# Statistics of x in groups, and another order of VectorE's first work, in a gated linear attention stage

## The chip, the cores and the metric

The kernel runs on the 8 cores of one Trainium2 chip. Each core computes one of 8 sequences of 1024 tokens on its own; nothing is exchanged. The time of a run is that of the slowest core, in microseconds of the device. Engines are named as in the profile: PE is TensorE, DVE VectorE, ACT ScalarE, POOL GpSimd, SP the queue that issues all the transfers. Instructions of one engine run in the order of the program; between engines a semaphore is waited for.

## The reference, cut to what matters

```python
x = x + attn_a(layernorm(x), ...)     # gated linear attention: the stage of this change
x = x + ffn(layernorm(x), ...)        # weights and activations rounded to 4 bits in blocks of 16
x = x + attn_b(layernorm(x), ...)     # causal softmax attention
x = x + ffn(layernorm(x), ...)

def attn_a(x, wq, wk, wv, wo, wg1, wg2, norm_w):      # 1024 x 256, two heads of 128
    q, k, v = silu(x @ wq), sigmoid(x @ wk), x @ wv
    f = 1 - k
    theta = cumsum(sign(f - 0.5)) * pi
    qr, kr = concat(q * cos(theta), q * sin(theta)), concat(k * cos(theta), k * sin(theta))
    # for each token:  S = S * f + kr v^T ;  o = (qr / 16) S
    out = o * sigmoid(x @ wg1 @ wg2)
    return layernorm(out) * norm_w @ wo
```

`layernorm` subtracts a row's mean and divides by the root of its variance plus 1e-5.

## The kernel before

A sequence is 8 tiles of 128 tokens; x stays in SBUF as `x_all`. The first stage, `gla_phase` (to about 160 us), does the gated linear attention. A tile's scores, which decay with every token, are put together from a diagonal and seven levels of blocks of 1, 2, 4 ... 64 tokens: for a level VectorE multiplies half of the queries by products of the decays (`query_level`, L1126), GpSimd half of the keys (`key_level`, L1366), TensorE multiplies the two (`scores`), and VectorE (`take_level`, L1144) or ScalarE (`take_direct`) puts the result into `att`.

Each engine's program is a row of slots, t = -2 to 9, written out by hand in `slot(t, p)`. Slot t works on four tiles: levels 1 to 8 of tile t ("now"), levels 16 to 64 of tile t - 1 ("late"), the output of tile t - 2 ("last"), and the projections, running sums, angles and first level of tile t + 1 ("nxt"). A level with blocks of L tokens is called level L in the text; `query_level(j, p, i)` makes the queries ready for level 2^i. Buffers hold three tiles.

Two more things run in the slots. The first is the statistics of x. In slot t VectorE takes mean and variance of tile t + 2 (`statistics`, L1061 and L1065). GpSimd adds eps (L1372), raises to the power -0.5 (L1377) and multiplies by minus the mean (L1380), in `minus_root`, so that ScalarE can normalise with a scale and a shift (`normalise`, L1476). The same three steps on GpSimd serve the output's normalisation, after `gate_output` (L1155 to L1160) of tile t - 2. The second is the rounding of the feed-forward weights, held in the memory of `att_QT`, in pieces of 640 columns, `PIECES`: one in each slot from -1 on. VectorE does six steps on it (`weights`, stages 0 to 5: L1188 the largest of each block, L1195, L1202, L1208, L1213 the division, L1222 the exponents), ScalarE two in the next slot (`weights_roundings`, L1491 and L1493), GpSimd an addition (`weights_shift`, L1395) in that slot and a subtraction (`weights_round`, L1401) at the start of the one after, where VectorE scales it back (`weights_rescale`, L1228). VectorE's six steps stand among its other work, each waiting for the one before.

On TensorE some multiplications of the identity with itself (`keep_streaming`, L232) stand ahead of waits, in numbers from the table `IDLE_MATMULS`; their results are not used. SP issues the transfers in this order: identity, tiles 0 and 1 of x, the projections' weights, `gate`, `up`, tiles 2 to 7 of x, `down`, the level masks, and the rest.

## Time and profile before

| | us |
|---|---|
| Median of 3 runs | 535.11 (534.64 to 535.84) |
| The profiled execution, its own time | 535.94 |
| Its span on the slowest core (core 4) | 534.1 |
| Spans of the 8 cores | 531.4 to 534.1 |
| VectorE's first `query` (tile 0), in the span | 14.04 |
| Start of a `query` in slots 1, 2, 3, 4 | 34.85, 50.20, 66.58, 82.83 |

A span runs from the first to the last instruction; 1.8 us of the profiled execution lie around it. The time of a run follows the slowest core. A share of busy time is a mean over five stages with different limits, so the view by stretches and the timelines of single slots are to be read beside it. In a timeline a duration includes what the instruction waits for after it has started. The cores differ by 1.7 us in when the first tiles of x land; from there on their programs run alike.

### The profile page before, as it was taken

To read this page: it belongs to the slowest core of one execution; us is meant where nothing else is said; L and a number is where in the kernel's file an instruction comes from. 1 tells how busy PE (TensorE), PEld (TensorE's weight loads), DVE (VectorE), ACT (ScalarE), POOL (GpSimd) and SP (SyncE) were. 2 spreads that over 40 slices of the span, in tenths; PEclk is the share of its full clock that TensorE was granted. 3 is DMA by queue.
4 is the path that set the end of the run, shared out by engine and by line. 5 is a ranking of instruction groups with operands and counts; after the bars stand their busy time and mean duration, and the time that the engine had idled before them with its cause. 6 is when DMAs were issued, how large, how long until landed. Compare 5 with 4: busy or idle time off the path is not lost.

```text
span 534.1 us, 9450 instructions; the slowest of 8 cores (531.4 to 534.1 us)
## 1 busy us (share of the span) xinstructions
PE 481.5 (90%) x3308; PEld 326.7 (61%) x3308; DVE 408.1 (76%) x885; ACT 253.8 (48%) x584; POOL 258.4 (48%) x342
## 2 busy tenths in 40 slices
PE   3988888888988998998998899999999988999996
PEld 3878777777875755666655745444544326665664
DVE  0899898888586899857378788986778433898965
ACT  2644566664443111235777356666667773111121
POOL 3489999999733766658653004000000120656451
PEclk9999999999999999999999899999999999999999
DMA  7930000000003000000000000000000000000000
GB/s 200 284 84 2 1 1 2 1 1 2 1 1 79 2 1 0 1 2 0 1 0 1 2 2 3 2 2 1 2 1 2 2 2 0 2 10 10 21 10 31
DMA packets 8129, 10.32 MB, mean 19 GB/s; under 512 B 969, under 2 KB 7634, under 8 KB 8018
## 3 DMA queue, kind: packets, MB, share of 16 engines
q1 hardware_dynamic: 8082, 9.71, 6.9%
q8 instruction: 27, 0.44, 0.3%
q14 instruction: 20, 0.16, 0.1%
HBM read 8.60 MB, written 1.05 MB: 18 GB/s over the span
## 4 chain that ended last, share of the span: by engine, by line
PE 51%; DVE 29%; issue 10%; ACT 6%; POOL 4%; DMA 0%; DVEq 0%; ACTq 0%; POOLq 0%
PE att_OT_ps L2392 6%; PE att_ST L2375 6%; PE ffn_shared_ps L778 5%; PE att_MX L1974 5%; PE ffn_up_ps L659 4%; PE ffn_gate_ps L659 3%; DVE att_maxes L2215 2%; PE gla_z_ps L1767 2%; DVE gla_queries L1126 2%; DVE front_xn L218 2%; PE ffn_hT_ps L744 2%; PE ffn_gate_ps L677 2%; DVE ffn_hq L166 2%; DVE ffn_h L114 2%; DVE ffn_hscale L87 1%
## 5 line engine op out<-in xcount | busy, mean ns | idle before, releaser
L2329 ACT ACTIVATE att_PT<-att_ST 128x512 f32<-128x512 f32 (+3 forms) x192 | 83.1, 494 | 31.7 <-PE att_ST L2378 23.1
L2215 DVE TENSOR_REDUCE att_maxes<-att_MX 128x1 f32<-128x512 f32 (+3 forms) x141 | 83.5, 656 | 15.8 <-PE att_MX L1977 9.8
L206 POOL TENSOR_SCALAR front_rstd<-front_mv 128x1 f32<-128x1 f32 x16 | 8.2, 512 | 136.0 <-DVE front_mv L200 135.9
L2375 PE MATMUL att_ST<-att_QT,att_KT 128*128 128x512 bf16 (+3 forms) x192 | 60.7, 329 | 2.7 <-ACT att_PT L2329 2.1
L1974 PE MATMUL att_MX<-att_KT,att_QT 128*128 128x512 bf16 (+3 forms) x176 | 53.5, 331 | 1.0 <-DVE att_maxes L2215 0.6
L778 PE MATMUL ffn_shared_ps<-wdT,ffn_hqT 128*128 128x256 f32 x192 | 48.5, 394 | 1.4 <-ACT ffn_hqT L616 0.9
L1366 POOL TENSOR_TENSOR gla_keys<-gla_keys,gla_prod 128x256 f32<-128x256 f32 x55 | 42.3, 775 | 3.7 <-PE gla_score_ps L1710 2.6
L599 ACT ACTIVATE ffn_silu<-ffn_gate_ps 128x704 f32<-128x704 f32 x16 | 12.1, 757 | 66.1 <-PE ffn_gate_ps L659 60.0
L135 POOL TENSOR_TENSOR ffn_h<-ffn_h,ffn_hmagic 128x704 f32<-128x704 f32 x15 | 25.1, 1676 | 37.5 <-DVE ffn_hmagic L128 37.5
L778 PEld LDWEIGHTS ffn_shared_ps<-wdT,ffn_hqT 128*128 128x128 f32 x192 | 33.8, 189 | 15.2 <-issue 6.4
L659 PE MATMUL ffn_up_ps<-wuT,ffn_xqT 128*128 128x352 f32 x128 | 43.1, 460 | 0.0
L659 PE MATMUL ffn_gate_ps<-wgT,ffn_xqT 128*128 128x352 f32 x128 | 41.7, 469 | 1.1 <-ACT ffn_xqT L622 1.1
L2392 PE MATMUL att_OT_ps<-att_PT,att_V 128*32 128x512 f32 (+3 forms) x384 | 41.0, 498 | 0.4 <-ACT att_PT L2329 0.4
L2375 PEld LDWEIGHTS att_ST<-att_QT,att_KT 128*128 128x128 bf16 x192 | 18.4, 97 | 34.8 <-ACT att_PT L2329 25.8
L1126 DVE TENSOR_TENSOR gla_queries<-gla_queries,gla_prod 128x256 f32<-128x256 f32 x56 | 30.4, 544 | 6.9 <-PE gla_score_ps L1703 4.4
L1709 PE MATMUL gla_score_ps<-gla_queries,gla_keys 128*128 128x64 f32 x160 | 26.5, 285 | 8.1 <-DVE gla_att L1144 4.7
L659 PEld LDWEIGHTS ffn_gate_ps<-wgT,ffn_xqT 128*128 128x128 f32 x128 | 23.4, 190 | 15.5 <-issue 2.6
L1709 PEld LDWEIGHTS gla_score_ps<-gla_queries,gla_keys 128*128 128x128 f32 x160 | 23.1, 190 | 12.6 <-DVE gla_att L1144 9.3
L659 PEld LDWEIGHTS ffn_up_ps<-wuT,ffn_xqT 128*128 128x128 f32 x128 | 23.1, 190 | 10.1
L1974 PEld LDWEIGHTS att_MX<-att_KT,att_QT 128*128 128x128 bf16 x176 | 17.1, 97 | 18.4 <-DVE att_maxes L2215 12.4
L2378 PE MATMUL att_ST<-att_w_mask_k,ident_b 128*128 128x128 bf16 x128 | 27.6, 219 | 0.0
L337 DVE TENSOR_TENSOR ffn_h<-ffn_up_ps,ffn_silu 128x704 f32<-128x704 f32 x16 | 14.3, 892 | 16.3 <-PE ffn_up_ps L659 10.8
(277 smaller groups left out, 1221.2 us busy)
## 6 DMA issues: line engine op xcount, KB each, us to landing
att_KT<-const_fills SPq DMA_DIRECT2D x1, 1024.0 KB, 13.5
att_QT<-const_fills SPq DMA_DIRECT2D x1, 1024.0 KB, 7.8
out<-x_all SPq DMA_DIRECT2D x8, 128.0 KB, 1.7
x_all<-x SPq DMA_DIRECT2D x1, 768.0 KB, 10.0
att_QT<-L_ffn_w_down SPq DMA_DIRECT2D x1, 704.0 KB, 10.5
att_QT<-L_ffn_w_gate SPq DMA_DIRECT2D x1, 640.0 KB, 7.3
att_QT<-L_ffn_w_up SPq DMA_DIRECT2D x1, 640.0 KB, 9.0
gla_mask<-const_level_masks SPq DMA_DIRECT2D x1, 448.0 KB, 9.6
```

Source lines behind the costliest of these rows:

```text
L135: self.nc.gpsimd.tensor_tensor(q.data[:, p, :], q.data[:, p, :], q.magic[:, p, :], ALU.add).then_inc(self.done[q.name + "_shifted"], 1)
L659: last = nc.tensor.matmul(out[:, a, 0:HALF], xqT[:, p, k, :], wT[:, k, a * HALF:(a + 1) * HALF], start=k == 0, stop=k == KD - 1)
L778: last = nc.tensor.matmul(down_ps, hqT[0:rows, 1 - p, k, :], wdT[0:rows, k, :], start=k == 0, stop=k == HK - 1)
L1126: V.tensor_tensor(second, second, for_both(product_pairs(p, i - 1)[:, :, 0], L), ALU.mult).then_inc(done["qs%d" % i], 1)
L1366: G.tensor_tensor(first, first, for_both(product_pairs(p, i - 1)[:, :, 1], L), ALU.mult).then_inc(done["ks%d" % i], 1)
L1709: mm(out, cosines(keys, p)[:, s], halves(cosines(queries, p)[:, s], L)[:, :, 1, :], start=True, stop=False)
L1974: last = nc.tensor.matmul(out[:, n, :], attention["QT"][:, qh, h, at:at + P], attention["KT"][:, h, k_first:k_first + keys], start=True, s ...
L2215: VE.tensor_reduce(unit_maxima(maxes, u), unit_part(MX[:, u % UNIT_RING, :], u), AX.X, ALU.max).then_inc(done["unit_max"], 1)
L2329: A(PT[:, m % 2, hh, cs:QHALF], ST[:, (GROUP * m + hh) % SCORE_RING, cs:QHALF], ACT.Exp, scale=SCALE_B).then_inc(done["exp"], 1)
L2375: last = mm(ST[:, n % SCORE_RING, cs:QHALF], KT[:, h, kt * P:(kt + 1) * P], QT[:, qh, h, cs:QHALF], start=True, stop=not diag)
L2378: last = mm(ST[:, n % SCORE_RING, cs:cs + P], ident_b[:, :], w["mask_k"][:, :], start=False, stop=True)
L2392: last = mm(OT_ps[hh * 32:(hh + 1) * 32, cs:QHALF], V[:, kt, at:at + VCOLS], PT[:, m % 2, hh, cs:QHALF], start=kt == 0, stop=kt == HALF_TI ...
```

## The change

For the statistics of x, `mv`, `rstd` and `shift` hold all 8 tiles. The groups are tiles 0 and 1, tiles 2 and 3, tiles 4 to 7. VectorE takes the statistics of a group, then negates the means and adds eps to the variances with two operations on the whole group (`group_moments`); GpSimd raises to the power -0.5 and multiplies, one operation each for a group (`inverse_deviations`). For the outputs VectorE negates and adds eps, GpSimd makes only the root, and ScalarE multiplies the shift by it.

On VectorE slots -2 to 0 are replaced by `opening()`, in which the weights' stages stand in two blocks. Tiles 4 and 5 have their statistics there, tiles 6 and 7 in slot 1. On GpSimd and ScalarE the steps on the first piece of weights move to the end of slot 0, behind `key_starts` of tile 1. On TensorE the multiplications ahead of tile 1's transposition go from 14 to 2, and 6 are added in slot 2, between the diagonal and level 16. Tiles 2 to 7 of x are now transferred ahead of `up`.

```diff
--- before.py
+++ after.py
@@ -836,10 +836,14 @@
 
 DEEP = 3
 
-IDLE_MATMULS = {(-1, "x"): 14, (0, "v"): 4, (0, "level 2"): 3, (0, "x"): 3, (0, "level 4"): 3,
-                (1, "level 2"): 6, (1, "level 64"): 7, (1, "level 4"): 3, (2, "level 2"): 5, (2, "level 64"): 9,
+IDLE_MATMULS = {(-1, "x"): 2, (0, "v"): 4, (0, "level 2"): 3, (0, "x"): 3, (0, "level 4"): 3,
+                (1, "level 2"): 6, (1, "level 64"): 7, (1, "level 4"): 3, (2, "level 16"): 6, (2, "level 2"): 5, (2, "level 64"): 9,
                 (CHUNKS - 2, "level 8"): 9, (CHUNKS - 1, "level 8"): 5, (CHUNKS, "output"): 5,
                 (CHUNKS + 1, "output"): 12, (CHUNKS + 1, "out"): 3}
+
+
+STATISTICS_TILES = {0: (4, 5), 1: (6, 7)}
+STATISTICS_GROUPS = ((0, 2), (2, 4), (4, CHUNKS))
 
 
 
...
@@ -1060,9 +1064,15 @@
                     dve.wait_ge(loads["x"][j], 16)
                 V.bn_stats(stats[:, p, :], x[:, j, :]).then_inc(done["stats"], 1)
                 dve.wait_ge(done["stats"], j + 1)
-                if j >= DEEP:
-                    dve.wait_ge(done["xn"], j - DEEP + 1)
-                V.bn_aggr(mv[:, p, :], stats[:, p, :]).then_inc(done["moments"], 1)
+                V.bn_aggr(mv[:, j, :], stats[:, p, :]).then_inc(done["moments"], 1)
+
+            def group_moments(n):
+
+                first, end = STATISTICS_GROUPS[n]
+                dve.wait_ge(done["moments"], end)
+                V.tensor_scalar(shift[:, first:end], mv[:, first:end, 0], -1.0, None, ALU.mult)
+                V.tensor_scalar(rstd[:, first:end], mv[:, first:end, 1], EPS, None,
+                                ALU.add).then_inc(done["var_eps"], 1)
 
             def query(j, p):
 
@@ -1158,6 +1168,9 @@
                 V.bn_stats(ostats[:, p, :], o[:, p, :]).then_inc(done["ostats"], 1)
                 dve.wait_ge(done["ostats"], j + 1)
                 V.bn_aggr(omv[:, p, :], ostats[:, p, :]).then_inc(done["omoments"], 1)
+                dve.wait_ge(done["omoments"], j + 1)
+                V.tensor_scalar(oshift[:, p, :], omv[:, p, 0:1], -1.0, None, ALU.mult)
+                V.tensor_scalar(orstd[:, p, :], omv[:, p, 1:2], EPS, None, ALU.add).then_inc(done["ovar_eps"], 1)
 
             def split_bias():
 
@@ -1272,8 +1285,10 @@
                 if late:
                     query_level(t - 1, p_late, 5)
                     take_level(t - 1, p_late, 4)
-                if there(t + 2):
-                    statistics(t + 2, (p + 2) % DEEP)
+                for j in STATISTICS_TILES.get(t, ()):
+                    statistics(j, j % DEEP)
+                if t == 1:
+                    group_moments(2)
                 if t > tiles:
                     gate_output(t - 2, p_last)
                 next_front(t, "normalise", 0, 1)
@@ -1317,8 +1332,46 @@
                     query_starts(t + 1, p_next)
                     query_level(t + 1, p_next, 0)
 
+            def opening():
+
+                statistics(0, 0)
+                statistics(1, 1)
+                group_moments(0)
+                query(0, 0)
+                running_sums(0, 0)
+                decays(0, 0)
+                for n in range(3):
+                    deltas(0, 0, n)
+                query_starts(0, 0)
+                query_level(0, 0, 0)
+                statistics(2, 2)
+                statistics(3, 0)
+                group_moments(1)
+                take_diagonal(0, 0)
+                query(1, 1)
+                running_sums(1, 1)
+                query_level(0, 0, 1)
+                take_level(0, 0, 0)
+                decays(1, 1)
+                for n in range(len(WEIGHT_STAGES)):
+                    weights(-1, n)
+                for j in STATISTICS_TILES[0]:
+                    statistics(j, j % DEEP)
+                query_level(0, 0, 2)
+                take_level(0, 0, 1)
+                for n in range(3):
+                    deltas(1, 1, n)
+                for n in range(len(WEIGHT_STAGES)):
+                    weights(0, n)
+                query_level(0, 0, 3)
+                take_level(0, 0, 2)
+                query_starts(1, 1)
+                query_level(1, 1, 0)
+
             dve.wait_ge(loads["ident"], 16)
-            in_slots(slot, -2, tiles + 2, DEEP)
+            opening()
+            for t in range(1, tiles + 2):
+                slot(t, t % DEEP)
             dve.wait_ge(loads["masks"], 2 * 16)
             for n, name in enumerate(("mask_q", "mask_k")):
                 V.tensor_copy(attention["w"][name][:], loads["score_masks"][:, n, :])
@@ -1366,27 +1419,23 @@
                 G.tensor_tensor(first, first, for_both(product_pairs(p, i - 1)[:, :, 1], L),
                                 ALU.mult).then_inc(done["ks%d" % i], 1)
 
-            def minus_root(j, p, name, spread, out, shift, moments):
-
-                pool.wait_ge(done[moments], j + 1)
-                G.tensor_scalar(out[:, p, :], spread[:, p, 1:2], EPS, None,
-                                ALU.add).then_inc(done["%s_steps" % name], 1)
-                pool.wait_ge(done["%s_steps" % name], 2 * j + 1)
-                if j == 0:
+            def inverse_deviations(n):
+
+                first, end = STATISTICS_GROUPS[n]
+                pool.wait_ge(done["var_eps"], n + 1)
+                if n == 0:
                     pool.wait_ge(done["made"], MADE)
-                G.tensor_tensor(out[:, p, :], out[:, p, :], minus_half[:, :],
-                                ALU.pow).then_inc(done["%s_steps" % name], 1)
-                pool.wait_ge(done["%s_steps" % name], 2 * j + 2)
-                G.tensor_scalar(shift[:, p, :], spread[:, p, 0:1], out[:, p, :], -1.0, ALU.mult,
-                                ALU.mult).then_inc(done[name], 1)
-
-            def inverse_deviation(j, p):
-
-                minus_root(j, p, "rstd", mv, rstd, shift, "moments")
+                G.tensor_tensor(rstd[:, first:end], rstd[:, first:end],
+                                minus_half[:, :].to_broadcast([P, end - first]), ALU.pow).then_inc(done["root"], 1)
+                pool.wait_ge(done["root"], n + 1)
+                G.tensor_tensor(shift[:, first:end], shift[:, first:end], rstd[:, first:end],
+                                ALU.mult).then_inc(done["rstd"], 1)
 
             def inverse_output_deviation(j, p):
 
-                minus_root(j, p, "orstd", omv, orstd, oshift, "omoments")
+                pool.wait_ge(done["ovar_eps"], j + 1)
+                G.tensor_tensor(orstd[:, p, :], orstd[:, p, :], minus_half[:, :],
+                                ALU.pow).then_inc(done["orstd"], 1)
 
             def weights_shift(n):
 
...
@@ -1427,14 +1477,15 @@
                     key_level(t - 1, p_late, 5)
                 if now:
                     key_level(t, p, 1)
-                if there(t + 2):
-                    inverse_deviation(t + 2, (p + 2) % DEEP)
+                if t == 1:
+                    inverse_deviations(2)
                 if now:
                     key_products(t, p, 3)
                 if late:
                     key_level(t - 1, p_late, 6)
-                for n in PIECES.get(t - 1, ()):
-                    weights_shift(n)
+                if t != 0:
+                    for n in PIECES.get(t - 1, ()):
+                        weights_shift(n)
                 if now:
                     key_products(t, p, 4)
                     key_level(t, p, 2)
@@ -1450,6 +1501,11 @@
                     key_products(t, p, 7)
                 if nxt:
                     key_starts(t + 1, p_next)
+                if t == -1:
+                    inverse_deviations(1)
+                if t == 0:
+                    for n in PIECES[-1]:
+                        weights_shift(n)
                 if 0 <= t - tiles < front.READY:
                     front.x_rows.round_all(pool, t - tiles)
 
@@ -1470,15 +1526,17 @@
 
             def normalise(j, p):
 
-                act.wait_ge(done["rstd"], j + 1)
+                act.wait_ge(done["rstd"], 1 + [first <= j < end for first, end in STATISTICS_GROUPS].index(True))
                 if j >= DEEP:
                     act.wait_ge(done["x_turned"], j - DEEP + 1)
-                A(xn[:, p, :], x[:, j, :], ACT.Identity, bias=shift[:, p, :],
-                  scale=rstd[:, p, :]).then_inc(done["xn"], 1)
+                A(xn[:, p, :], x[:, j, :], ACT.Identity, bias=shift[:, j:j + 1],
+                  scale=rstd[:, j:j + 1]).then_inc(done["xn"], 1)
 
             def normalise_output(j, p):
 
                 act.wait_ge(done["orstd"], j + 1)
+                A(oshift[:, p, :], oshift[:, p, :], ACT.Copy, scale=orstd[:, p, :]).then_inc(done["oshift"], 1)
+                act.wait_ge(done["oshift"], j + 1)
                 A(o[:, p, :], o[:, p, :], ACT.Identity, bias=oshift[:, p, :],
                   scale=orstd[:, p, :]).then_inc(done["on"], 1)
 
...
@@ -1629,6 +1691,9 @@
                     normed_out(t + 2, (p + 2) % DEEP)
                 if nxt:
                     output_gate(t + 1, p_next)
+                if t == 0:
+                    for n in PIECES[-1]:
+                        weights_roundings(n)
                 if late:
                     take_direct(t - 1, p_late, 6)
                 if last:
...
@@ -1824,6 +1889,7 @@
                 before, after = TURN_GROUPS.get(t, ([], []))
                 if now:
                     diagonal(t, p)
+                idle(t, "level 16")
                 if late:
                     scores(t - 1, p_late, 4)
                 if now:
@@ -2565,7 +2631,7 @@
                                 (rows[0:tail, (t * HK + HK - 1) * D:(t + 1) * HK * D], m[full:INNER, :], rows_loaded[n])]
             weight_rows += [(rows[:, 2 * HK * D:].rearrange("p (r k) -> p r k", k=INNER), by_rows(f["down"]),
                              rows_loaded["down"])]
-            weight_rows.insert(4, (x[:, 2:BATCH * CHUNKS, :], by_tile[:, 2:BATCH * CHUNKS, :], x_loaded[2]))
+            weight_rows.insert(2, (x[:, 2:BATCH * CHUNKS, :], by_tile[:, 2:BATCH * CHUNKS, :], x_loaded[2]))
             later = [(dst, src, gla_loaded[use]) for dst, src, use in gla_loads[5:]]
             later += [(masks[:, i, :], consts[n], masks_loaded) for i, n in enumerate(("mask_q", "mask_k"))]
             later += [(dst, src, att_loaded) for dst, src in att_loads]
```

On VectorE, in slots -1 and 0 from the first query of tile 0 on, the order before was this (the names: `gla_mv` mean and variance, `gla_q_start` and `gla_queries` the queries, `gla_turn` the running sums, `gla_prod` the decays, `att_QT` the weights):

```order
L1072 SCALAR_TENSOR_TENSOR gla_q_start<-gla_z_ps,gla_sig 128x256
L1188 TENSOR_REDUCE att_QT<-att_QT 128x40
L1195 TENSOR_SCALAR att_QT<-att_QT 128x40
L1061 BN_STATS gla_stats<-x_all 128x6
L1065 BN_AGGR gla_mv<-gla_stats 128x2
L1202 RECIPROCAL att_QT<-att_QT 128x40
L1085 SCALAR_TENSOR_TENSOR gla_turn<-gla_sign,gla_turns,gla_ones 128x128 x2
L1208 TENSOR_SCALAR att_QT<-att_QT 128x40
L1213 TENSOR_TENSOR att_QT<-att_QT 128x640
L1222 TENSOR_SCALAR att_QT<-att_QT 128x640
L1096 TENSOR_TENSOR gla_prod<-gla_flip,gla_f 128x256
L1103 SCALAR_TENSOR_TENSOR gla_delta<-gla_turn,gla_delta 128x256 x3
```

And now:

```order
L1082 SCALAR_TENSOR_TENSOR gla_q_start<-gla_z_ps,gla_sig 128x256
L1095 SCALAR_TENSOR_TENSOR gla_turn<-gla_sign,gla_turns,gla_ones 128x128 x2
L1106 TENSOR_TENSOR gla_prod<-gla_flip,gla_f 128x256
L1113 SCALAR_TENSOR_TENSOR gla_delta<-gla_turn,gla_delta 128x256 x3
L1119 TENSOR_TENSOR gla_q_start<-gla_q_start,gla_delta 128x256
L1129 TENSOR_TENSOR gla_queries<-gla_q_start,gla_prod 128x512
...
L1106 TENSOR_TENSOR gla_prod<-gla_flip,gla_f 128x256
L1201 TENSOR_REDUCE att_QT<-att_QT 128x40
L1208 TENSOR_SCALAR att_QT<-att_QT 128x40
L1215 RECIPROCAL att_QT<-att_QT 128x40
L1221 TENSOR_SCALAR att_QT<-att_QT 128x40
L1226 TENSOR_TENSOR att_QT<-att_QT 128x640
```

The six operations on `att_QT` that stood between the first query (L1072) and the deltas (L1103) of tile 0 now follow as one block (L1201 to L1235) behind tile 1's decays (L1106), and the first level of tile 0's queries (L1129) comes ahead of all of them.

On GpSimd, slot 0 and the start of slot 1 before, from the key starts of tile 0 on:

```order
L1358 TENSOR_TENSOR gla_keys<-gla_keys,gla_delta 128x256
L1349 TENSOR_TENSOR gla_prod<-gla_prod 128x128
L1349 TENSOR_TENSOR gla_prod<-gla_prod 128x64
L1366 TENSOR_TENSOR gla_keys<-gla_keys,gla_prod 128x256
L1372 TENSOR_SCALAR gla_rstd<-gla_mv 128x1
L1377 TENSOR_TENSOR gla_rstd<-gla_rstd,minus_half 128x1
L1380 TENSOR_SCALAR gla_shift<-gla_mv,gla_rstd 128x1
L1349 TENSOR_TENSOR gla_prod<-gla_prod 128x32
L1395 TENSOR_TENSOR att_QT<-att_QT 128x640
L1349 TENSOR_TENSOR gla_prod<-gla_prod 128x16
L1366 TENSOR_TENSOR gla_keys<-gla_keys,gla_prod 128x128x2
L1349 TENSOR_TENSOR gla_prod<-gla_prod 128x8
```

And now:

```order
L1411 TENSOR_TENSOR gla_keys<-gla_keys,gla_delta 128x256
L1428 TENSOR_TENSOR gla_rstd<-gla_rstd,minus_half 128x2
L1431 TENSOR_TENSOR gla_shift<-gla_shift,gla_rstd 128x2
L1402 TENSOR_TENSOR gla_prod<-gla_prod 128x128
L1402 TENSOR_TENSOR gla_prod<-gla_prod 128x64
L1419 TENSOR_TENSOR gla_keys<-gla_keys,gla_prod 128x256
...
L1402 TENSOR_TENSOR gla_prod<-gla_prod 128x2
L1411 TENSOR_TENSOR gla_keys<-gla_keys,gla_delta 128x256
L1444 TENSOR_TENSOR att_QT<-att_QT 128x640
L1419 TENSOR_TENSOR gla_keys<-gla_keys,gla_prod 128x32x8
L1450 TENSOR_TENSOR att_QT<-att_QT 128x640
```

The three steps of tile 2's statistics are now two for tiles 2 and 3 and stand ahead of tile 0's products; the addition on the weights (L1395, now L1444) has moved from the middle of the slot to behind tile 1's key starts (L1411).

On TensorE, at the start of slot 2, between the diagonal (L1679 and L1680, now L1744 and L1745) and level 16 of tile 1, before:

```order
L1680 MATMUL gla_bank<-gla_q_start,gla_keys 128x128
L1679 MATMUL gla_bank<-gla_q_start,gla_keys 128x128
L1680 MATMUL gla_bank<-gla_q_start,gla_keys 128x128
L1709 MATMUL gla_score_ps<-gla_queries,gla_keys 128x64
L1710 MATMUL gla_score_ps<-gla_queries,gla_keys 128x64
```

And now:

```order
L1745 MATMUL gla_bank<-gla_q_start,gla_keys 128x128
L1744 MATMUL gla_bank<-gla_q_start,gla_keys 128x128
L1745 MATMUL gla_bank<-gla_q_start,gla_keys 128x128
L232 MATMUL gla_u_ps<-ident 128x128 x6
L1774 MATMUL gla_score_ps<-gla_queries,gla_keys 128x64
L1775 MATMUL gla_score_ps<-gla_queries,gla_keys 128x64
```

Six multiplications of the identity, into `gla_u_ps`, have come in between the two.

## Rows read from the trace of the kernel before

**Rows 1.** The page's head and its busy times with their shares
```profile
span 534.1 us, 9450 instructions; the slowest of 8 cores (531.4 to 534.1 us)
...
PE 481.5 (90%) x3308; PEld 326.7 (61%) x3308; DVE 408.1 (76%) x885; ACT 253.8 (48%) x584; POOL 258.4 (48%) x342
```

**Rows 2.** Stretches: length; busy us of PE, PEld, DVE, ACT, POOL (instructions); PEclk, DMA, GB/s
```profile
34.80:50.20 15.40, 13.51 (x119) 12.06 (x119) 15.30 (x32) 5.96 (x18) 14.62 (x21) 1.00 0.01 2
66.60:82.80 16.20, 13.70 (x120) 12.10 (x120) 14.71 (x34) 10.17 (x30) 15.50 (x24) 1.00 0.01 2
```

**Rows 3.** The chain that ended last, slot 3: start, us, what
```profile
73.23 1.78 issue
...
77.46 0.43 PE gla_score_ps L1709 x2
```

**Rows 4.** Timeline, VectorE, slot 3: start, us, engine, line, operation, [idle before]
```profile
66.58 0.43 DVE L1072 SCALAR_TENSOR_TENSOR gla_q_start<-gla_z_ps,gla_sig 128x256 f32<-128x256 f32 x1 [1.35 <-ACT gla_sig L1513]
...
68.60 0.42 DVE L1061 BATCH_NORM_STATS2 gla_stats<-x_all 128x6 f32<-128x256 f32 x1
...
69.16 0.37 DVE L1202 RECIPROCAL att_QT<-att_QT 128x40 f32<-128x40 f32 x1
69.44 1.24 DVE L1085 TENSOR_TENSOR_SCAN gla_turn<-gla_sign,gla_turn,gla_ones 128x128 f32<-128x128 f32 x2
...
73.01 2.07 DVE L1228 TENSOR_TENSOR att_QT<-att_QT 128x640 f32<-128x640 f32 x1
...
76.98 0.42 DVE L1144 COPY_PREDICATED gla_att<-gla_mask,gla_score_ps 128x128 f32<-128x128 int32 x1
...
82.83 0.42 DVE L1072 SCALAR_TENSOR_TENSOR gla_q_start<-gla_z_ps,gla_sig 128x256 f32<-128x256 f32 x1 [1.35 <-ACT gla_sig L1513]
```

**Rows 5.** Timeline, GpSimd, slot 3
```profile
68.60 1.42 POOL L1366 TENSOR_TENSOR gla_keys<-gla_keys,gla_prod 128x256 f32<-128x256 f32 x2
70.11 0.22 POOL L1372 TENSOR_SCALAR gla_rstd<-gla_mv 128x1 f32<-128x1 f32 x1
...
72.87 1.53 POOL L1395 TENSOR_TENSOR att_QT<-att_QT 128x640 f32<-128x640 f32 x1
```

**Rows 6.** Timeline, TensorE, slot 3: level 2, and the last before level 4
```profile
71.50 0.44 PE L1709 MATMUL gla_score_ps<-gla_queries,gla_keys 128*128 128x64 f32 x2 [0.97 <-DVE gla_att L1144]
...
76.48 0.60 PE L1786 MATMUL gla_bank<-gla_w_g,gla_g 128*128 128x256 f32 x2
```

**Rows 7.** Timeline, VectorE, opening (slots -1 and 0)
```profile
14.04 0.42 DVE L1072 SCALAR_TENSOR_TENSOR gla_q_start<-gla_z_ps,gla_sig 128x256 f32<-128x256 f32 x1 [7.76 <-ACT gla_sig L1513]
...
16.16 0.76 DVE L1085 TENSOR_TENSOR_SCAN gla_turn<-gla_sign,gla_turns,gla_ones 128x128 f32<-128x128 f32 x2
...
17.03 0.85 DVE L1213 TENSOR_TENSOR att_QT<-att_QT 128x640 f32<-128x640 f32 x1
17.91 0.49 DVE L1222 TENSOR_SCALAR att_QT<-att_QT 128x640 int32<-128x640 int32 x1
...
20.48 1.10 DVE L1119 TENSOR_TENSOR gla_queries<-gla_q_start,gla_prod 128x512 f32<-128x512 f32 x1
...
27.59 1.77 DVE L1126 TENSOR_TENSOR gla_queries<-gla_queries,gla_prod 128x256 f32<-128x256 f32 x1
...
33.87 0.86 DVE L1126 TENSOR_TENSOR gla_queries<-gla_queries,gla_prod 128x256 f32<-128x256 f32 x1
```

**Rows 8.** Timeline, GpSimd, opening
```profile
16.34 0.57 POOL L1377 TENSOR_TENSOR gla_rstd<-gla_rstd,minus_half 128x1 f32<-128x1 f32 x1
```

**Rows 9.** Timeline, TensorE, multiplications that only keep it busy, slots -1 and 2
```profile
14.47 3.29 PE L232 MATMUL gla_bank<-ident 128*128 128x128 f32 x28
...
54.26 1.38 PE L232 MATMUL gla_u_ps<-ident 128*128 128x128 f32 x10
```

**Rows 10.** Timeline, GpSimd, slot 6: from the first step of a root to the next level
```profile
123.40 0.28 POOL L1372 TENSOR_SCALAR gla_orstd<-gla_omv 128x1 f32<-128x1 f32 x1
...
124.95 0.83 POOL L1366 TENSOR_TENSOR gla_keys<-gla_keys,gla_prod 128x256 f32<-128x256 f32 x1
```


## What the change will do, predicted before its run

> **What bounds the kernel now.** I read the page first: a span of 534.1 us, TensorE busy for 90% of it and VectorE for 76% [rows 1]. Those are averages over five stages, and the change touches one, the first, up to about 160 us. So the second view is the table by stretches. In slot 1 VectorE is busy for 15.30 of 15.40 us; in slot 3, which stands for slots 2 to 5, for 14.71 of 16.20, and GpSimd for 15.50 [rows 2]. The third view is the chain that ended last. In slot 3 it lies on VectorE, with 1.78 us of "issue" in the middle, until TensorE starts level 4 at 77.46 [rows 3]. What the "issue" is, the timelines show: VectorE's rescaling of a weight piece starts at 73.01 and takes 2.07 us, while GpSimd's addition on the next piece runs from 72.87 for 1.53 [rows 4, 5]. The two engines do not run such operations at once; one waits. The scan shows the same: 1.24 us beside two key levels in slot 3 and 0.76 in the opening [rows 4, 5, 7].
>
> A period of slot 3 is 82.83 - 66.58 = 16.25 us [rows 4]. It has two parts: 10.88 us from a `query` to the start of level 4 on TensorE (66.58 to 77.46) [rows 3, 4], where VectorE works without a gap, and 5.37 us through TensorE (level 4, the projections of a later tile, level 8) and ScalarE (the sigmoids), at whose end VectorE has idled for 1.35 us [rows 4]. Only what shortens the first part shortens a period.
>
> **Statistics of x, part by part.** A tile's statistics cost VectorE 69.16 - 68.60 = 0.56 us, inside the first part of a period [rows 4]. Slots 2 to 5 lose one each; the opening gets two more and slot 1 one, and tile 1's move to a time in which VectorE idled (7.76 us before 14.04 [rows 7]). So of all this moving only 0.56 us is saved outright, and the rest is moved within an engine that is full on both sides. Three groups of two small operations are new; each I put at 0.25 us, from the 0.22 of GpSimd's like operation plus the wait for the aggregation [rows 5]. Tile 0 now waits for tile 1's statistics, which takes 0.56 and the small pair, less the step that GpSimd no longer does (0.22 and its wait): its chain starts 0.5 us later.
>
> **The opening.** I replayed it from the durations of the rows, from the first `query` at 14.04 to the last level-16 query of tile 0 at 33.87, which is 19.83 us before [rows 7]. After, the first `query` is at 14.04 + 0.5 = 14.54. The scan waits for the signs, the deltas for ScalarE's angles: nothing of weights fills those gaps, and `query_level(0, 0, 0)` ends near 19.7, 1.9 us earlier than before (20.48 + 1.10 [rows 7]). TensorE has tile 1's projection done near 19.9 and diagonal and level 1 near 21.1, so VectorE is not stopped there. But the weights that had filled the gaps follow in one block. A step that needs the one before it starts 0.03 us after its end (17.03 + 0.85 = 17.88, then 17.91 [rows 7]); one that does not starts about 0.1 before it. With five such steps a piece costs 0.55 us more in one block than interleaved, twice 1.1. Four statistics lie in this stretch where two did: +1.12. The group pair: +0.25. The later start: +0.5. The gaps without work, 0.87, against 0.73 of waiting before: +0.1. Collisions: one 256-column level took 1.77 us at 27.59 against the 0.42 of one alone [rows 7], 1.35 lost to GpSimd's addition on a piece. That addition moves to the end of slot 0, where it meets the second block of weights, so about 1.1 comes back; with smaller overlaps I take 2.75 after for some 3.3 before, -0.55. The sum is 1.1 + 1.12 + 0.25 + 0.5 + 0.1 - 0.55 = +2.5; I take **+2.3 us**, as some of the stall hides in collisions, with ends +1.2 and +2.8. Of this, 1.12 is work that later slots no longer have.
>
> Slot 1 gets one statistics more (0.56) and the last group (0.25); GpSimd's three small steps become two, but the scan no longer starts behind two key levels (1.24 against 0.76 [rows 4, 7]) and loses about 0.5 less. **+0.1** there, ends -0.3 and +0.6.
>
> **TensorE in slot 2.** Six more streams of the identity stand between diagonal and level 16. Ten rows of such streams took 1.38 us [rows 9]; six streams are twelve rows, about 1.6. Part lies in a wait for VectorE that was there, and some 0.6 to 0.9 us push level 4 later. I set that against what slot 2 would otherwise gain: **0** for slot 2, ends -0.4 and +0.4. The twelve removed in slot -1 (28 rows of 3.29 us become four [rows 9]) had stood in a wait and free nothing.
>
> **Slots 3 to 5.** VectorE loses 0.56 and gets two small operations and the wait for the output's aggregation, 0.27: 0.29 us net. The rest hangs on phase. GpSimd loses four small steps in a slot and starts each key level when TensorE has it ready, some 0.9 us earlier, so the two key levels that hold up the scan are done sooner. The addition on the weights waits for ScalarE, whose start follows the scan, so the collision with the rescaling stays but moves forward by as much. By that replay level 4 is ready 0.5 to 0.9 us sooner. The cap is TensorE: from level 2 (71.50) to the end of the gate projection (77.08) it works nearly without a gap, 5.58 us, and level 4 stands behind it [rows 6]; it is 0.38 us ahead now, plus 0.55 by which level 2 moves. I take 0.7 for each of the three, **-2.1 us**, ends -0.9 and -2.8.
>
> **Slot 6 and the end.** In slot 6 the chain lies on GpSimd. An output tile's root takes 124.95 - 123.40 = 1.55 us up to the next key level [rows 10]; with the root alone some 0.65 remain. **-0.9**, ends -0.4 and -1.3; the later slots are bound by TensorE. The last tile's root stands before ScalarE with nothing to hide it; two steps of 0.2 to 0.3 us leave GpSimd [rows 10] and a short one comes to ScalarE: **-0.3**. ScalarE's added eight operations otherwise lie in its idle time (busy 10.17 of 16.20 [rows 2]). The transfer of x that is now ahead of `up` costs nothing: tiles 2 to 7 are first read near 19.7, and `up` only after that.
>
> **A rule beside it.** The row first: GpSimd's root of 128x1 ran from 16.34 for 0.57 us, inside VectorE's scan, which took the same 0.76 us as when nothing is beside it [rows 7, 8]. So I charge the small steps nothing on VectorE. The Trainium skill, page "SBUF — State Buffer", section "Who interferes with whom", has it that an operation of VectorE with two SBUF inputs and one of GpSimd exclude each other for their whole length. By that rule taking away four small steps in a slot frees VectorE as well, which is the first rival; for operations of 640 columns the trace agrees with it, for those of one column it doesn't.
>
> **The sum.** +2.3 + 0.1 + 0 - 2.1 - 0.9 - 0.3 = -0.9 us. The profiled execution took 535.94 us (1.8 around its span), the median of the runs is 535.11; taken from the latter, **534.2 us**.
>
> **Rivals.** (1) The small steps did hold VectorE up, and slots 3 to 5 reach TensorE's cap: 3 x 0.93 = -2.8, slot 6 -1.3, the opening only +1.2: with +0.1 and -0.3 the sum is -3.1, **532.0 us**. For it speaks that GpSimd is busy 15.50 of 16.20; against it the root inside the scan. (2) The other side: the block of weights in slot 0 costs its full +2.5 and is not paid back, because in slots 3 to 5 the phase falls badly: GpSimd's key levels again reach the scan, and only the 0.29 us net is gained. 2.5 + 0.1 - 0.9 - 0.4 (slot 6's low end) - 0.3 = +1.0; with slot 1 at its upper end +1.5, **536.4 us**. It decides against the change once the gain of a slot is below 0.4 us. (3) TensorE falls to the lower of its two levels of clock in slot -1, where it was kept streaming for 3.29 us [rows 9] and now waits for a gate. A row of 128 columns takes 3.29 / 28 = 0.117 us at the upper level; tile 1's projection has sixteen, and at half the clock they take up to 1.9 us more. VectorE, which had some work left, stands still for some 1.4 of it, and the time is 534.2 + 1.4 = 535.6 us, no change. (4) The change does not bring what it says, as VectorE would still meet weights first: the new program's order rules it out, so no chance goes to it.
>
> **How the numbers follow.** The forecast has 0.42, rival 1 0.30, rival 2 0.18, rival 3 0.10. What a measurement of this kernel can tell from no change is 0.2%, 1.07 us, so 534.04 is the border to faster and 536.18 to slower. Of the forecast 0.16 lies below 534.04, 0.21 within, 0.05 above; rival 1 is all faster but for 0.01; rival 3 has 0.08 within and 0.02 above; rival 2 has 0.03 within and 0.15 above. Together faster 0.45, same 0.33, slower 0.22. The range runs from 531.5 (rival 1 and a half more) to 536.8 (rival 2 and a little); the forecast's own is 533.0 to 535.4.
>
> **What would show it.** The first level of tile 0's queries ends 1.9 us earlier; the level-16 query of tile 0 starts 2.3 later; slots 3 to 5 have periods of 15.5 to 15.6 us; slot 2 still takes about 16.4. The rescaling still takes over 1.5 us. It is wrong if the periods stay at 16.2, or if the opening keeps its lead of 1.9 us through slot 0.

## The result, and the profile after

| | before | after |
|---|---|---|
| time, median (range) | 535.36 us (534.64 to 536.96, and two of 552.47 and 590.64) | 536.77 us (536.32 to 536.90) |
| ratio to before | | 1.0024, 95% interval 1.0014 to 1.0034 |
| profiled execution, its span | 535.94, 534.1 | 536.9, 535.1 |
| mean granted clock of TensorE, by core | 0.997 to 1.0 | 0.984 to 0.993 |

Slower by 0.24%, that is 1.3 us, where the prediction had 0.9 us faster. Executions that took some per cent longer, with cores at a lower clock, such as the two named in the table, are left out of this ratio and of all ratios and median spans below. Head and busy times of the page of the changed kernel:
```profile
span 535.1 us, 9418 instructions; the slowest of 8 cores (532.5 to 535.1 us)
...
PE 482.6 (90%) x3296; PEld 329.6 (62%) x3296; DVE 414.5 (77%) x907; ACT 255.5 (48%) x592; POOL 244.4 (46%) x308
```
Against [rows 1] GpSimd works 14.0 us less and VectorE 6.4 us more. Shares do not say where the time went; landmarks do. The table cuts each core's timeline at VectorE's first statistics, at its `query` instructions (one a slot), at the split of the biases and at the feed-forward's first activation, and gives the median of the eight cores of a profiled execution, in us. The last column is the median of the whole; as each column has a median of its own, the differences of the columns add up to 1.1 and not to 1.34.

| | first `query` | slots -1, 0 | slot 1 | slot 2 | slots 3 to 5 | slot 6 to biases | to next stage | the rest | whole |
|---|---|---|---|---|---|---|---|---|---|
| before | 8.41 | 20.81 | 15.35 | 16.38 | 48.78 | 33.68 | 14.93 | 369.09 | 527.49 |
| after | 8.93 | 22.89 | 16.87 | 15.87 | 46.62 | 33.04 | 14.75 | 369.56 | 528.83 |
| difference | +0.52 | +2.08 | +1.52 | -0.51 | -2.16 | -0.64 | -0.18 | +0.47 | +1.34 |
| predicted | +0.5 | +1.8 | +0.1 | 0 | -2.1 | -0.9 | -0.3 | 0 | -0.9 |

Slot 3 on VectorE (core 6, as all rows of after in this section), which answers to [rows 4], then the addition on the weights on GpSimd, which answers to [rows 5], and the start of level 4 on TensorE, which answers to [rows 3]:
```profile
70.55 0.42 DVE L1082 SCALAR_TENSOR_TENSOR gla_q_start<-gla_z_ps,gla_sig 128x256 f32<-128x256 f32 x1 [0.31 <-ACT gla_sig L1571]
...
72.97 1.29 DVE L1095 TENSOR_TENSOR_SCAN gla_turn<-gla_sign,gla_turn,gla_ones 128x128 f32<-128x128 f32 x2
...
74.83 1.01 DVE L1226 TENSOR_TENSOR att_QT<-att_QT 128x640 f32<-128x640 f32 x1
...
77.01 1.50 DVE L1241 TENSOR_TENSOR att_QT<-att_QT 128x640 f32<-128x640 f32 x1
...
86.09 0.42 DVE L1082 SCALAR_TENSOR_TENSOR gla_q_start<-gla_z_ps,gla_sig 128x256 f32<-128x256 f32 x1 [0.32 <-ACT gla_sig L1571]
```
```profile
76.28 1.54 POOL L1444 TENSOR_TENSOR att_QT<-att_QT 128x640 f32<-128x640 f32 x1 [1.13 <-ACT att_QT L1551]
```
```profile
80.88 0.43 PE L1774 MATMUL gla_score_ps<-gla_queries,gla_keys 128*128 128x64 f32 x2 [0.21 <-DVE gla_att L1154]
```
The period is 15.54 us where it was 16.25, the rescaling takes 1.50 in place of 2.07, and VectorE's idle time at the slot's end is 0.31 in place of 1.35. Level 4 starts 10.33 us after the `query` in place of 10.88.

The opening on VectorE, which answers to [rows 7]: first `query`, level 1 of tile 0's queries, and the second slot's division of weights.
```profile
14.33 0.42 DVE L1082 SCALAR_TENSOR_TENSOR gla_q_start<-gla_z_ps,gla_sig 128x256 f32<-128x256 f32 x1 [7.49 <-ACT gla_sig L1571]
...
18.36 1.10 DVE L1129 TENSOR_TENSOR gla_queries<-gla_q_start,gla_prod 128x512 f32<-128x512 f32 x1
...
32.48 2.10 DVE L1226 TENSOR_TENSOR att_QT<-att_QT 128x640 f32<-128x640 f32 x1
```
Level 1 ends 5.13 us after the first `query`; before it was 20.48 + 1.10 - 14.04 = 7.54 [rows 7]. What TensorE does meanwhile: levels 4 and 8 of tile 0 and tile 2's projection between them, then core 6 by stretches.
```profile
29.26 0.69 PE L1774 MATMUL gla_score_ps<-gla_queries,gla_keys 128*128 128x64 f32 x2 [2.66 <-DVE gla_att L1154]
...
30.34 3.76 PE L1832 MATMUL gla_z_ps<-gla_xnT,gla_w_qk 128*128 128x128 f32 x16
35.70 0.69 PE L1774 MATMUL gla_score_ps<-gla_queries,gla_keys 128*128 128x64 f32 x2 [1.59 <-DVE gla_att L1154]
```
```profile
28.50:42.30 13.80, 11.45 (x52) 10.62 (x53) 13.11 (x32) 2.90 (x7) 8.20 (x12) 0.52 0.21 45
```
TensorE stood idle for 2.66 us, waiting for VectorE, which was at the block of weights, and for most of the next 14 us it has 0.5 of its clock, 1.2 GHz in place of 2.4; the projection takes 3.76 us where the same sixteen rows take 2.03 in slot 3, at the full clock. All eight cores show it, for 7 to 14 us each; before, only one did, briefly.

Slot 1 on GpSimd, VectorE and TensorE of the changed kernel:
```profile
41.98 1.02 POOL L1428 TENSOR_TENSOR gla_rstd<-gla_rstd,minus_half 128x4 f32<-128x4 f32 x1 [0.17 <-DVE gla_rstd L1074]
43.08 0.27 POOL L1431 TENSOR_TENSOR gla_shift<-gla_shift,gla_rstd 128x4 f32<-128x4 f32 x1
43.31 0.23 POOL L1402 TENSOR_TENSOR gla_prod<-gla_prod 128x32 f32<-128x32 f32 x1
43.51 3.41 POOL L1419 TENSOR_TENSOR gla_keys<-gla_keys,gla_prod 128x256 f32<-128x256 f32 x1
46.88 1.72 POOL L1444 TENSOR_TENSOR att_QT<-att_QT 128x640 f32<-128x640 f32 x1
```
```profile
43.44 0.86 DVE L1226 TENSOR_TENSOR att_QT<-att_QT 128x640 f32<-128x640 f32 x1
44.22 0.81 DVE L1241 TENSOR_TENSOR att_QT<-att_QT 128x640 f32<-128x640 f32 x1
44.95 0.42 DVE L1136 TENSOR_TENSOR gla_queries<-gla_queries,gla_prod 128x256 f32<-128x256 f32 x1
45.29 0.48 DVE L1235 TENSOR_SCALAR att_QT<-att_QT 128x640 int32<-128x640 int32 x1
45.69 0.42 DVE L1106 TENSOR_TENSOR gla_prod<-gla_flip,gla_f 128x256 f32<-128x256 f32 x1
...
46.36 0.43 DVE L1154 COPY_PREDICATED gla_att<-gla_mask,gla_score_ps 128x128 f32<-128x128 int32 x1
46.59 0.60 DVE L1113 SCALAR_TENSOR_TENSOR gla_delta<-gla_turn,gla_delta 128x256 f32<-128x256 f32 x1
47.60 1.28 DVE L1136 TENSOR_TENSOR gla_queries<-gla_queries,gla_prod 128x256 f32<-128x256 f32 x1 [0.40 <-PE gla_score_ps L1768]
```
```profile
49.98 0.29 PE L1774 MATMUL gla_score_ps<-gla_queries,gla_keys 128*128 128x64 f32 x1 [0.94 <-POOL gla_keys L1419]
```
And the same place before, on GpSimd and VectorE of the same core:
```profile
38.38 0.99 POOL L1380 TENSOR_SCALAR gla_shift<-gla_mv,gla_rstd 128x1 f32<-128x1 f32 x1
39.33 0.82 POOL L1349 TENSOR_TENSOR gla_prod<-gla_prod 128x32 f32<-128x32 f32 x1
40.12 0.80 POOL L1366 TENSOR_TENSOR gla_keys<-gla_keys,gla_prod 128x256 f32<-128x256 f32 x1
```
```profile
40.36 0.90 DVE L1222 TENSOR_SCALAR att_QT<-att_QT 128x640 int32<-128x640 int32 x1
41.18 1.76 DVE L1096 TENSOR_TENSOR gla_prod<-gla_flip,gla_f 128x256 f32<-128x256 f32 x1
```
Before, VectorE's run (division, rescaling, query level) fell on GpSimd's small steps, and the key level of 64 got through in 0.80 us; it was VectorE that was held up behind it, 0.90 and 1.76 us for operations that now take 0.48 and 0.42. Now the root of four tiles stands ahead of the key level, and the key level meets the run: 3.41 us, to 46.92, when VectorE's copy out of PSUM (L1154) has just ended and its own wait for TensorE is 0.3 us away. The keys for level 4 then come late, and TensorE waits 0.94 us for GpSimd. That was the picture; whether it is also the cause is what the runs had to tell.

### The profile page after: what moved, and what is told of

Same layout as the page of the kernel before. It is cut to its first block, busy times and chain, and to the rows that moved or that the text cites. A ratio compares the mean times of both kernels' runs of the same rounds, so it can differ in the third digit from the quotient of the medians.

```text
span 535.1 us, 9418 instructions; the slowest of 8 cores (532.5 to 535.1 us)
## 1 busy us (share of the span) xinstructions
PE 482.6 (90%) x3296; PEld 329.6 (62%) x3296; DVE 414.5 (77%) x907; ACT 255.5 (48%) x592; POOL 244.4 (46%) x308
## 3 DMA queue, kind: packets, MB, share of 16 engines
HBM read 8.60 MB, written 1.05 MB: 18 GB/s over the span
## 4 chain that ended last, share of the span: by engine, by line
PE 52%; DVE 28%; issue 7%; ACT 5%; POOL 4%; DMA 2%; SPq 2%; DVEq 0%; ACTq 0%
PE att_OT_ps L2458 6%; PE att_ST L2441 5%; PE ffn_shared_ps L778 5%; PE att_MX L2040 5%; PE ffn_up_ps L659 4%; DVE att_maxes L2281 3%; PE ffn_gate_ps L659 3%; DMA gla_mask<-const_level_masks 2%; PE gla_score_ps L1774 2%; DVE front_xn L218 2%; PE ffn_hT_ps L744 2%; PE gla_z_ps L1832 2%; PE ffn_gate_ps L677 2%; DVE ffn_hq L166 2%; POOL gla_keys L1419 2%
## 5 line engine op out<-in xcount | busy, mean ns | idle before, releaser
L1419 POOL TENSOR_TENSOR gla_keys<-gla_keys,gla_prod 128x256 f32<-128x256 f32 x55 | 49.6, 906 | 16.5 <-PE gla_score_ps L1775 12.6
L1774 PE MATMUL gla_score_ps<-gla_queries,gla_keys 128*128 128x64 f32 x160 | 28.4, 299 | 10.9 <-DVE gla_att L1154 7.3
L1774 PEld LDWEIGHTS gla_score_ps<-gla_queries,gla_keys 128*128 128x128 f32 x160 | 25.0, 203 | 15.0 <-DVE gla_att L1154 9.7
L2040 PEld LDWEIGHTS att_MX<-att_KT,att_QT 128*128 128x128 bf16 x176 | 17.1, 97 | 18.5 <-DVE att_maxes L2281 12.2
L337 DVE TENSOR_TENSOR ffn_h<-ffn_up_ps,ffn_silu 128x704 f32<-128x704 f32 x16 | 14.3, 891 | 16.3 <-PE ffn_up_ps L659 10.8
```

Of the source, the lines that this page charges most:

```text
L1419: G.tensor_tensor(first, first, for_both(product_pairs(p, i - 1)[:, :, 1], L), ALU.mult).then_inc(done["ks%d" % i], 1)
L1774: mm(out, cosines(keys, p)[:, s], halves(cosines(queries, p)[:, s], L)[:, :, 1, :], start=True, stop=False)
L2040: last = nc.tensor.matmul(out[:, n, :], attention["QT"][:, qh, h, at:at + P], attention["KT"][:, h, k_first:k_first + keys], start=True, s ...
```

## Experiments

Two theories of the loss in slot 1 stood against each other at first: P, GpSimd's key level of 64 kept waiting, and C, TensorE's clock. Two more came up on the way: G, the group's root is in the wrong place, and W, VectorE's own work is paid in full wherever it stands. Beside the ratio stands the median span over all cores and executions, since the time itself is that of the slowest core; for before it is 532.7 us (532.7, 532.7 and 532.8 on the three chips of these runs), for after 533.9. "Fillers" are the multiplications of the identity on TensorE.

| run | ratio to before (95%) | median span | slots -1, 0 | slot 1 | slot 2 | slots 3 to 5 |
|---|---|---|---|---|---|---|
| e1_stream | 1.0007 (0.9998 to 1.0016) | 533.5 | 23.15 | 16.43 | 15.85 | 46.62 |
| e2_keys_first | 1.0029 (1.0017 to 1.0040) | 534.2 | 23.19 | 17.07 | 15.77 | 46.62 |
| e3_old_opening | 0.9989 (0.9979 to 1.0000) | 532.5 | 21.84 | 16.68 | 15.85 | 46.62 |
| e4_output_alone | 0.9974 (0.9964 to 0.9984) | 531.3 | 20.82 | 15.35 | 16.21 | 47.78 |
| e5_stream_late_root | 1.0015 (1.0006 to 1.0024) | 533.1 | 22.94 | 15.84 | 16.04 | 46.62 |
| e6_old_opening_late_root | 0.9998 (0.9989 to 1.0007) | 532.35 | 21.68 | 16.46 | 16.38 | 46.62 |
| e7_spread_roots | 1.0011 (1.0002 to 1.0020) | 532.55 | 20.84 | 15.63 | 16.18 | 47.54 |
| e8_roots_alone | 0.9977 (0.9968 to 0.9986) | 531.0 | 21.04 | 15.67 | 16.03 | 47.38 |
| e9_roots_later | 0.9967 (0.9955 to 0.9979) | 530.6 | 20.81 | 15.35 | 16.03 | 47.39 |
| e10_no_filler | 1.0045 (1.0033 to 1.0057) | 533.9 | 22.90 | 16.96 | 15.63 | 46.62 |
| e11_two_tiles_later | 1.0038 (1.0026 to 1.0050) | 533.75 | 22.93 | 15.69 | 16.45 | 46.75 |
| e12_changed_again | 1.0025 (1.0012 to 1.0037) | 534.1 | 23.09 | 16.95 | 15.85 | 46.62 |

### TensorE kept at its clock

Nine and eleven more fillers stand ahead of levels 4 and 8 in slot 0:

```
-  ... (0, "x"): 3, (0, "level 4"): 3,
+  ... (0, "x"): 3, (0, "level 4"): 12, (0, "level 8"): 11,
```


> The changed kernel, with nine more filler matmuls ahead of the level-4 products of slot 0 and eleven ahead of its level-8 products, so that TensorE does not stand idle there (2.66 and 1.6 us on core 6) and its clock should stay at 2.4 GHz up to slot 1. Theory P (the long loss of slot 1 is GpSimd's key level of 64, kept waiting while VectorE runs two-input operations back to back; 3.41 us on core 6): that key level stands behind the root of the group of four on GpSimd, which waits for VectorE and not for TensorE, so it still starts about when VectorE's divide starts; slot 1 stays at 16.2 to 17 us and only some 0.3 to 0.7 us go (the waits for slower products at the end of slot 0): 536.2 to 536.6. Theory C (TensorE at 1.2 GHz for 7 to 14 us is what loses slot 1): slot 1 falls to 15.9 us or less and the time by 1.2 to 1.8 us: 535.0 to 535.6.

Theory C falls for slot 1. On core 2 the clock is whole from slot 0 on, and yet the key level takes as long as ever (stretches of slots 0 and 1, then GpSimd):
```profile
26.00:36.00 10.00, 8.32 (x74) 7.93 (x73) 9.59 (x22) 4.27 (x10) 3.40 (x5) 1.00 0.53 115
37.36:53.79 16.43, 13.71 (x122) 12.41 (x123) 14.08 (x37) 5.51 (x16) 16.00 (x20) 1.00 0.01 2
```
```profile
42.61 3.40 POOL L1419 TENSOR_TENSOR gla_keys<-gla_keys,gla_prod 128x256 f32<-128x256 f32 x1
```
Six other cores still have 3 to 7 us of the low clock in slot 0 or 1; seven of the eight have slot 1 at 16.42 to 16.43. What the slot is made of, the second stretch tells: VectorE is busy for 14.08 us of 16.43, where before it was for 15.30 of 15.40 [rows 2]. So it does not work longer, it waits: over the cores (medians) it is idle for 2.35 us of slot 1, and was for 0.10 before. It waits for TensorE, and TensorE for GpSimd, for the long key level itself at level 64 and again for keys at level 4 (core 2):
```profile
46.16 0.30 PE L1767 MATMUL gla_score_ps<-gla_queries,gla_keys 128*64 128x64 f32 x2 [0.97 <-POOL gla_keys L1419]
...
49.08 0.41 PE L1774 MATMUL gla_score_ps<-gla_queries,gla_keys 128*128 128x64 f32 x2 [0.95 <-POOL gla_keys L1419]
```
Both numbers of theory P came, 16.43 and 536.39 us. Slot 1 falls by 0.44 us only, the median span by 0.4 to 0.6: that much is the clock's, less what the fillers cost (slots -1 and 0 are 0.26 longer). It is no price per us of low clock: two cores of the change have 7 us of it from 37 us on and a slot 1 of 16.15 and 16.22, shorter than here. The ratios of this run and of the change (1.0007 against 1.0024) say up to 0.9 us, with intervals that overlap a little.

### The key level let through

```
+                if t == 1:
+                    dve.wait_ge(done["ks6"], 1)
                 weights(t, 4)
```


> The changed kernel, with one wait more: in slot 1 VectorE does not start the divide of the weights before GpSimd has finished the key level of 64 of tile 0. Theory P (that key level is kept waiting by VectorE's run): it takes 0.8 us instead of 2.7 to 3.4, VectorE loses 0.8 us by the wait and has it back from the waits at levels 4, 8 and 16 that follow (2.2 us on core 6): slot 1 15.5 to 16.0 us, total 535.6 to 536.2. Theory C (TensorE's clock loses it): the wait is only added: slot 1 0.5 to 0.8 us longer, total 537.2 to 537.6.

VectorE waits for the key level of 64 before the division. The key level now takes 0.62 us, as P wanted, and nothing is won: slot 1 is 17.07 us, and the time of 537.3 us lies in theory C's range, though slot 1 grew by 0.1 to 0.2 and not by C's 0.5 to 0.8. GpSimd's next operation, the addition on the weights, meets VectorE's next query level, and now it is VectorE that stands:
```profile
43.31 2.21 POOL L1446 TENSOR_TENSOR att_QT<-att_QT 128x640 f32<-128x640 f32 x1 [0.78 <-ACT att_QT L1553]
```
```profile
42.57 0.82 DVE L1226 TENSOR_TENSOR att_QT<-att_QT 128x640 f32<-128x640 f32 x1 [0.51 <-POOL gla_keys L1421]
43.31 0.82 DVE L1241 TENSOR_TENSOR att_QT<-att_QT 128x640 f32<-128x640 f32 x1
44.05 1.76 DVE L1136 TENSOR_TENSOR gla_queries<-gla_queries,gla_prod 128x256 f32<-128x256 f32 x1
```
VectorE's idle time in slot 1 falls from 2.35 us to 0.72 and its busy time rises from 14.1 to 16.3 (medians over the cores). So the long key level is not a price that a wait can save: take one collision away with it, and the wait and the next collision take its place.

### The opening undone; the output's part alone

In e3 the opening alone is undone: `opening()` is replaced by the slots as before, the weights of slot 0 go back to their places on GpSimd and ScalarE, 14 fillers stand before x. The groups stay.
```
-STATISTICS_TILES = {0: (4, 5), 1: (6, 7)}
+STATISTICS_TILES = {-2: (0, 1), 0: (2, 3, 4, 5), 1: (6, 7)}
```


> The changed kernel with the opening alone undone: the instructions of all engines in slots -2 to 0 stand as in the kernel before (weights between the levels, 14 filler matmuls ahead of the turn of x), while the statistics of x stay in groups (tiles 0 and 1 in slot -2, 2 to 5 in slot 0, 6 and 7 in slot 1), GpSimd makes roots alone, and the fillers of slot 2 stay. If the opening's order is what costs (weights in blocks, TensorE's idle stretches, slot 1 as a consequence): slot 1 15.4 to 15.9 us, clock full, slots 3 to 5 at 15.5, the opening 1.5 to 2 us longer than before for three more tiles' statistics, total 533.6 to 534.8. If the groups cost it (root of four tiles on GpSimd ahead of the key level in slot 1): slot 1 stays at 16.3 to 17 us and the total at 536 or more.

In the total neither side of it came, 535.45 us; slot 1 is where the groups' side had it, 16.42 us on cores 0 to 3, whose clock is whole (16.9 to 17.1 on the others, with 3.4 us of the low clock in slot 0), where the opening's theory wanted 15.9 or less. VectorE idles for 2.35 to 2.36 us of it on all eight. So slot 1's loss does not come from the opening, and the opening's order costs 533.5 - 532.5 = 1.0 us beside it (e1 against e3), or 1.4 to 1.6 with the clock it loses.

e4 is the kernel before with the lines of the output's deviation alone.


> The kernel before with the output's part of the change alone: VectorE makes the negative mean and adds epsilon, GpSimd makes the root alone, ScalarE multiplies the shift; the statistics of x, the opening and the fillers are those of before. If the output's deviation carries the shorter period of slots 3 to 5 (16.26 before, 15.54 with the whole change): 15.5 to 15.8 us there and 16.0 in slot 2, total 533.2 to 534.0. If the statistics of x carry it (their three GpSimd steps and VectorE's 0.55 us a slot are gone from slots 2 to 5): the period stays at 16.1 to 16.3, total 535.0 to 535.6.

534.3 us: the output's part alone makes the kernel 0.26% faster. Slots 3 to 5 take 15.93 us each, 0.33 less than before, between the two expectations; the rest of the way to 15.54 belongs to the statistics of x.

### The group's root moved; the tiles spread

In e5 and e6 `inverse_deviations(2)` stands at the end of GpSimd's slot 1; e5 is otherwise e1, e6 is e3.

> The changed kernel with the fillers of e1_stream in slot 0, and with GpSimd's root of the group of tiles 4 to 7 (1.02 and 0.27 us) at the end of its slot 1 in place of ahead of the key level of 64. Theory G (the root stands in that key level's way, so that it starts together with VectorE's run of two-input operations and takes 3.41 us): the key level starts 1.5 us earlier and takes 0.6 to 0.9 us, slot 1 falls from 16.43 us to 15.9 or less, total 535.3 to 535.8. Theory W (slot 1 pays for VectorE's own added work, 0.57 us for a second tile's statistics and 0.33 us for the group's two small operations, over 15.35 us before: 16.25): slot 1 stays at 16.1 to 16.4, total 536.1 to 536.4.

> The kernel of e3_old_opening (opening undone, statistics in groups, roots alone) with the root of the group of tiles 4 to 7 at the end of GpSimd's slot 1. Theory G: slot 1 15.3 to 15.9 us in place of 16.4, total 534.4 to 534.9. Theory W: slot 1 16.1 to 16.4, total 535.2 to 535.5.

G holds for the key level: 0.62 us on core 2 of e5, slot 1 falls from 16.43 to 15.84, and VectorE's idle time in it from 2.35 us to 0.54. But the addition on the weights then waits 2.67 us for ScalarE and meets VectorE's run in its turn, and slot 2 gets 0.2 us longer, in e6 0.5 (where slot 1 is at 15.7 to 16.7, by core):
```profile
41.03 0.62 POOL L1419 TENSOR_TENSOR gla_keys<-gla_keys,gla_prod 128x256 f32<-128x256 f32 x1
44.31 1.86 POOL L1444 TENSOR_TENSOR att_QT<-att_QT 128x640 f32<-128x640 f32 x1 [2.67 <-ACT att_QT L1549]
```
Neither time is below its neighbour's. G had e5's slot 1 and missed both totals; W had e6's total and nearly e5's (536.46 against 536.4 at most), and missed both slots. The place of the root is worth 0.4 us of median span at most.

e7 is e3 with `{-2: (0, 1), 0: (2, 3), 1: (4,), 2: (5,), 3: (6,), 4: (7,)}`, a group and a late root for each of the last four tiles.

> The kernel of e3_old_opening, with tiles 4 to 7 no longer taken ahead as a group: one tile's statistics each in slots 1 to 4, its two small operations on VectorE behind them, and its root alone at the end of GpSimd's slot. If VectorE's work that is taken ahead is what slots 0 and 1 pay for (W): slot 0 about 1.1 us shorter than in e3, slot 1 15.4 to 15.8 us, slots 3 and 4 15.7 to 16.0 in place of 15.54, slot 5 at 15.54; total 534.2 to 534.9. If it is GpSimd's root of four tiles alone (G), slots 3 and 4 stay at 15.6 and slot 0 keeps its length: 534.6 to 535.

Slot by slot W has it right: slots -1 and 0 get 1.0 us shorter than in e3, slot 1 is at 15.63, slots 3 and 4 at 15.93, and the stretches add up to 0.8 us less; slot 5 is 15.67 where it had 15.54. The total does not show it: 536.32 us, outside both ranges, and a median span equal to e3's. Three of the eight cores of the profiled run have a slot 4 of 17.41 us at a clock of 0.90, where the others have 15.93 at 1.00; I take that to be the difference, without a run that tries it.

### Roots alone, and only where it pays

e8 is the kernel before with roots alone on GpSimd, for x and for the outputs, one tile at a time as before. VectorE's part for x:
```
 in statistics(j, p), behind bn_aggr
+                dve.wait_ge(done["moments"], j + 1)
+                V.tensor_scalar(shift[:, p, :], mv[:, p, 0:1], -1.0, None, ALU.mult)
+                V.tensor_scalar(rstd[:, p, :], mv[:, p, 1:2], EPS, None, ALU.add).then_inc(done["var_eps"], 1)
```


> The kernel of e4_output_alone (before with the output's part) with the same division of work for the statistics of x, in the places and one tile at a time as before: VectorE makes the negative mean and adds epsilon, GpSimd makes the root and multiplies the shift, no step is taken ahead. W: VectorE's 0.3 us a slot are paid in slots -1 to 1, where it hardly idles (slot 1 15.6 to 15.7), while slots 3 to 5 fall from 15.93 to 15.7 to 15.85 since two of GpSimd's steps less are kept out by VectorE: total 534.0 to 534.6. If only the moving of statistics out of the slots gives anything, slots 3 to 5 stay at 15.9 to 16.2: total 534.6 to 535.6.

W's numbers: slot 1 15.67, that is 0.32 for two small operations, slots 3 to 5 at 15.79, 534.1 us. Nothing is taken ahead here, and the kernel is 1.5 us of median span faster than e3, which differs by the groups, by what they take ahead, and besides by the six fillers of slot 2 and the order of the transfers. By stretches that is 0.66 at the first `query` (8.25 against 8.91), 0.80 in slots -1 and 0, 1.01 in slot 1, less 0.94 that e3 has back in slots 2 to 5.

e9 keeps GpSimd's three steps for tiles 0 to 3 (`if j < 4: minus_root(...)`), and leaves out VectorE's two for them.

> The kernel of e8_roots_alone, in which tiles 0 to 3 keep GpSimd's three steps of before, and VectorE takes the small operations only from tile 4, that is from slot 2 on. Theory W (in slots 0 and 1 every operation of VectorE is paid in full, in slots 2 to 5 hardly): slot 0 at 12.55 us and slot 1 at 15.35 as before, slot 2 16.0, slots 3 to 5 15.8: 0.6 to 0.9 us under e8, total 533.2 to 533.7, which would be under both kernels. If GpSimd's three steps cost as much in slots 0 and 1 as VectorE's two: as e8, 534.1.

533.43 us, 0.33% below before (0.21 to 0.45), 0.6% below the change: faster than both. Slots 1, 2 and 3 of it on core 6, which answer to [rows 2]:
```profile
34.10:49.45 15.35, 13.46 (x119) 12.01 (x119) 15.25 (x32) 5.93 (x17) 14.57 (x21) 1.00 0.01 2
49.45:65.47 16.02, 14.81 (x136) 13.63 (x137) 15.47 (x39) 8.95 (x26) 14.89 (x21) 1.00 0.00 1
65.47:81.27 15.80, 13.61 (x121) 12.17 (x121) 15.24 (x38) 10.41 (x31) 14.66 (x21) 1.00 0.01 2
```
VectorE is busy for 15.25 of 15.35 us in slot 1, where anything added shows at once, and idles for 0.55 us in the others.

### The fillers, and two tiles later

e10 is the change without `(2, "level 16"): 6`. e11 is e1 with tiles 6 and 7 as a group of their own in slot 2.

> The changed kernel without its six filler matmuls ahead of level 16 in slot 2. If they do what slot 2 gains (16.38 before, 15.86 with the change): slot 2 16.2 or longer, or TensorE at the lower clock in slot 2 or 3, total 537.0 to 538. If the gain is that of the steps taken off GpSimd and VectorE, slot 2 stays at 15.7 to 15.9: total 536.6 to 536.9.

Slot 2 takes 15.63 us without them, with the clock whole: they earn nothing and cost 0.2. The time of 537.89 us points the other way, but no stretch of its trace is longer than in e12 by more than 0.1 us at the median, and the median span is the same; its slowest core had slot 0 at 18.1. I leave the total open.

> The kernel of e1_stream (the change, with TensorE kept streaming in slot 0), with the statistics of tiles 6 and 7 in slot 2 in place of slot 1 as a group of their own, whose root stands at the end of GpSimd's slot 2; slot 1 keeps the group of tiles 4 and 5 (root of two tiles, about 0.7 us in place of 1.02). Theory W: slot 1 falls by the two tiles' 1.1 us, to 15.2 to 15.6 us, slot 2 grows by 0.6 to 1.1 us, total 535.4 to 536.2. If slot 1 is held by GpSimd's root ahead of the key level of 64 and not by VectorE's work: slot 1 stays over 16.1, total 536.8 or more.

Slot 1 -0.74, slot 2 +0.60, slots 3 to 5 +0.13: nothing is won, and W in its first form (slots from 2 on hardly pay) falls as well. Slot 1 ends at 15.69, just over W's 15.6, with VectorE idle for 0.07 us on six of the cores: there its own work fills the slot. In a pair, with its group's operations, two tiles cost about 0.37 us each in either place; one at a time, slots 3 and 4 pay 0.25 (e8) to 0.39 (e7) for a tile. The total of 537.22 lies over e1's by more than the slots; four of its cores show the stretch from biases to the next stage at 15.88 us in place of 14.75, with TensorE at a low clock. Core 1 of e11, and core 2, which has none of it:
```profile
152.00:156.00 4.00, 4.00 (x21) 3.50 (x21) 3.85 (x6) 1.22 (x3) 0.00 (x0) 0.64 0.00 0
```
```profile
152.00:156.00 4.00, 4.00 (x29) 3.47 (x29) 3.85 (x6) 2.18 (x4) 0.00 (x0) 1.00 0.00 0
```
Such a stretch appears on one to four cores in eight of the fourteen profiled executions here, and costs the core 1.1 us; what sets it off was not tried.

> The changed kernel once more, beside the others on this chip: 536.3 to 537.0, slot 1 16.1 to 17.2 us with TensorE at 1.2 GHz for 7 us or more of slots 0 and 1, slots 3 to 5 at 15.54; both theories say the same of it.

It repeats the result, with a median span of 534.1 us against 533.9: 0.2 us is what two such medians of one kernel differ by.

## Why the prediction was wrong

**The direction.** Forecast 534.2 and most likely faster; measured slower by 0.24%, on the side that had 0.22. The 536.77 us lie just inside the range. The failed step is one term: slot 1, **"+0.1 there, ends -0.3 and +0.6"**; it measured +1.52. Of that 0.44 goes with the clock (e1). The other 1.08 is a wait that the sum did not have: in e1 VectorE works 1.2 us less in slot 1 than before (14.07 in place of 15.25, medians) and idles 2.25 us more. The 0.5 us that I had credited came on its row (the scan took 0.76 where it had taken 1.24), and with it more that VectorE is no longer held up for (the decays 0.42 in place of 1.76); but GpSimd's root of four with the long key level behind it made TensorE wait, and VectorE for TensorE, which took it back and more. Moving the root away gave 0.59 in slot 1 (e5), of which slot 2 took 0.19. The second statistics and the pair, for which I had charged 0.56 and 0.25, are work of that size; what they cost a slot on their own is 0.32 for a pair (e8) and, in e11, 0.37 for a tile with its share of the group's operations. I had counted GpSimd's steps there, three to two, and had not asked how long the root of four is (1.02 and 0.27 us), what it waits for and which VectorE operation the key level behind it then meets.

**The opening: right within its range.** First `query` +0.52 against +0.5; level 1 ends 1.9 us earlier (5.13 against 7.54, less 0.52); up to the next slot +2.6 against +2.3 with an upper end of +2.8. The row that I had named, the level-16 query of tile 0, starts 3.0 us later (medians over the cores), past that end, and takes 0.43 in place of 0.86. The order with its blocks costs 1.05 us of slots -1 and 0 (the change against e3), 1.3 with e1's fillers, where the blocks had 1.1 in the sum. What I had not seen is TensorE: e3, without the blocks, has 0 to 3.4 us of the low clock there, the change 7 to 14.

**Slot 2: the mechanism wrong, in my favour.** 0 predicted, with an end of -0.4; -0.51 measured. I had the fillers cost what the slot would otherwise gain; they cost 0.2 (e10), and the slot gains 0.7.

**Slots 3 to 5: the size right, the road in part.** 15.54 us, -2.16 against -2.1. Level 4 comes 0.55 us sooner after the `query`, in the 0.5 to 0.9 that I had, and 0.16 come behind it. But the replay had the scan freed of the key levels, and it is not: 1.29 us against 1.24. What VectorE gains up to level 4 is the statistics' 0.56 and 0.57 of the rescaling, less the pair and 0.16 on the division. That the sum came out so near is in part luck. e4 and e8 add what I could not split: 0.33 of 0.72 us a slot come from the output's part, 0.14 from x's roots, 0.25 from statistics that are no longer there.

**Slot 6 and the end: sizes a little off.** -0.64 and -0.18 against -0.9 and -0.3; e4 has both (33.04 and 14.74) with nothing else changed.

**The rest, not foreseen:** +0.47, 0.36 of it at one place, below.

**The rivals.** Rival 3 had the right mechanism in the wrong slot: the clock did fall, in slot 0 where VectorE's weights hold level 4 up, and not in slot -1; its price was 1.4, the runs say 0.4 to 0.9. Rival 2 gave nearly the measured time, 536.4, and by the wrong road: slots 3 to 5 did pay the opening back, slot 1 spent it. (Its own terms, +1.0 or +1.5 on 535.11, give 536.1 or 536.6.) Rival 1, small steps that hold VectorE up, wanted 0.93 us for each of slots 3 to 5, and they gained 0.72. Yet e4 speaks for a part of it: two small steps fewer on GpSimd and two more on VectorE make a slot 0.33 us shorter. Whether those steps held VectorE up, or others now meet it at a better time, no run here separates. The Trainium skill, page "SBUF — State Buffer", section "Who interferes with whom", lets the two engines exclude each other for an operation's whole length, VectorE's with two SBUF inputs and GpSimd's that read SBUF. The key level of 3.41 us agrees in kind and goes further, as it waited through several operations of VectorE; before's 128x32 product agrees, 0.82 us under the rescaling against 0.23 free. My row of a 128x1 root inside a scan was true, and too narrow a ground for saying of the traces that small steps never wait: in slot 1 a 128x1 step (L1380) took 0.99 us beside the division, and takes 0.3 where it is free.

**As a whole**, in median spans: roots alone (e8) -1.7 us; groups, with what they take ahead, the fillers of slot 2 and the order of the transfers, +1.5 (e8 to e3); the opening's order +1.0 (e3 to e1); the clock about +0.5 (e1 to the change). That is +1.3, the measured difference; the steps lead from kernel to kernel, so they must add up, and in another order the shares could be others.

## What to carry to other kernels

When work is moved to "ahead", ask of the slot that receives it whether its engine idles there: VectorE at 15.25 of 15.35 us gave nothing for free, and statistics taken ahead of time cost there at least what they saved later. Splitting a chain of small steps so that each engine does what it does shortest was worth 1.7 us by itself; bundled with a rearrangement, that gain was lost and more. And where two engines exclude each other, name for each moved operation the one on the other side that it will now meet: the key level that met VectorE's full run took 3.41 us in place of 0.80, and the other engines waited behind it.

## What the runs showed of the hardware

The untouched attention stage became 0.36 us longer in every kernel that has the output's part, on all cores, and at one place. VectorE and GpSimd of core 1, first before, then after:
```profile
321.13 0.17 DVE L2228 CAST att_max_parts<-att_minus_max 128x16 bf16<-128x16 f32 x1
321.34 0.17 DVE L2230 TENSOR_TENSOR att_max_parts<-att_minus_max,att_max_parts 128x16 bf16<-128x16 f32 x1
```
```profile
321.39 4.85 POOL L2287 TENSOR_TENSOR x_all<-x_all,att_w_bo 128x256 f32<-128x256 f32 x7 [32.38 <-ACT att_OT L2302]
```
```profile
321.72 0.73 DVE L2294 CAST att_max_parts<-att_minus_max 128x16 bf16<-128x16 f32 x1
322.48 0.65 DVE L2296 TENSOR_TENSOR att_max_parts<-att_minus_max,att_max_parts 128x16 bf16<-128x16 f32 x1
```
```profile
321.69 3.47 POOL L2353 TENSOR_TENSOR x_all<-x_all,att_w_bo 128x256 f32<-128x256 f32 x5 [32.09 <-ACT att_OT L2368]
```
GpSimd's additions start when VectorE's two operations are under way or through before, and ahead of the first of them after. With a phase shifted by 0.29 us (0.26 behind the cast's start, against 0.03 ahead of it) two operations of 0.17 us last 0.73 and 0.65. That GpSimd is the cause is read from these rows and was not tried. Nor is it settled who goes first when both engines are ready: in slot 1 before, GpSimd's key level got in between two operations of VectorE's run (0.80 us, and VectorE's next 0.90), and in the change it did not (3.41 us, and 0.48).
